# One chunk of gate and up moved from the first stage to the last attention stage, and the last output tile in two column parts

### What does this kernel compute?

```python
xn = layernorm(x)                                   # x: 2 x 4096 x 2048
q, k, v = split(xn @ Wqkv.T + bqkv); q, k = rope(q), rope(k)    # 32 heads of 64
p = softmax([q @ sinks.T, where(|i - j| <= 64, q @ k.T, -inf)] / 8)
s = (p @ [sinks, v]) @ Wo.T + bo
h = silu(xn @ Wgate.T) * (xn @ Wup.T)               # 8192 wide
x = x + s * silu(h @ Wdown.T)
```

### What was edited?

Stage 0 now has one chunk of gate and up and not two: the one that stood ahead of the queries is gone, and the other stands behind the keys as before. Stage 8 has six chunks and not five, so 24 units for its 21 steps. In the last output half tile (output tile 15, second half) the sixteen matmuls of 512 columns become two times sixteen of 256, the second set into a PSUM bank of its own, and VectorE's two passes and the store are done for each part.

```diff
-CHUNKS = [2, 4, 2, 2, 2, 2, 2, 2, 5, 41]
+CHUNKS = [1, 4, 2, 2, 2, 2, 2, 2, 6, 41]
...
             out.append(("v", 1, tt))
-        out.extend([("g", 0, 0), ("g", 0, 1), ("u", 0, 0), ("u", 0, 1)])
         for i in range(2):
             out.extend([("q", st, i), ("q", st, i + 2)])
         for i in range(3):
             out.extend([("k", st, i), ("k", st, i + 3)])
-        del halves[0:2]
...
+                if m < 31:
+                    s.dma_start(out=d_out[m // 2, :, (m % 2) * 512:(m % 2) * 512 + 512],
+                                in_=ob[m % 4][:]).then_inc(s_out[m % 4], 16)
+                else:
+                    s.dma_start(out=d_out[15, :, 512:768], in_=ob[3][:, 0:256]).then_inc(s_out[3], 16)
+                    s.wait_ge(s_ob, 33)
+                    s.dma_start(out=d_out[15, :, 768:1024], in_=ob[3][:, 256:512]).then_inc(s_out[0], 16)
...
+                    for part in range(2 if (oc, hf) == (15, 1) else 1):
+                        ln = 256 if (oc, hf) == (15, 1) else 512
+                        for kc in range(16):
+                            if oc == 0 and hf == 0 and kc % 4 == 0:
+                                t.wait_ge(s_ol[kc // 4], 16)
+                            ins = t.matmul((ps_o if part else p)[:, 0:ln], w[:, kc * 128:(kc + 1) * 128],
+                                           o_sb[:, kc, hf * 512 + part * 256:hf * 512 + part * 256 + ln],
+                                           start=(kc == 0), stop=(kc == 15))
+                        ins.then_inc(s_mm, 1)
...
+            def output(m, part, psum, done):
+                oc, hf = m // 2, m % 2
+                cols = slice(256 * part, 512) if m < 31 else slice(256 * part, 256 * part + 256)
+                width = cols.stop - cols.start
+                v.wait_ge(s_mm, done)
+                v.scalar_tensor_tensor(ob[m % 4][:, cols], psum[:, 0:width], bo_pc[:, oc:oc + 1],
+                                       tg[hf][:, cols], OP.add, OP.mult).then_inc(s_free[(NU + 4 * oc + 2 + hf) % 4], 1)
+                v.wait_ge(s_ut[m % 4], 16 * (m // 4 + 1))
+                v.drain()
+                v.tensor_tensor(ob[m % 4][:, cols], ob[m % 4][:, cols], ut[m % 4][:, cols],
+                                OP.add).then_inc(s_ob, 1)
```

More of the change, by code:

```diff
@@ L411, in _ @@
                 s.wait_ge(s_ob, m + 1)
-                s.dma_start(out=d_out[m // 2, :, (m % 2) * 512:(m % 2) * 512 + 512],
-                            in_=ob[m % 4][:]).then_inc(s_out[m % 4], 16)
+                if m < 31:
[5 more added lines that the diff above has]
+                    s.dma_start(out=d_out[15, :, 768:1024], in_=ob[3][:, 256:512]).then_inc(s_out[0], 16)
                 if m + 4 < 32:
@@ L418, in _ @@
                                 ).then_inc(s_ut[m % 4], 16)
-            for i in range(4):
+            s.wait_ge(s_out[0], 144)
+            for i in range(1, 4):
                 s.wait_ge(s_out[i], 128)
@@ L726, in _ @@
                 n = NU + 4 * oc + 2 + hf
-                v.wait_ge(s_mm, NU + 10 * oc + 9 + hf)
                 v.wait_ge(s_gs, m + 1)
@@ L730, in _ @@
                     v.wait_ge(s_out[m % 4], 16 * (m // 4))
[L731 to L735, removed]
+                output(m, 0, bank[n % 4], NU + 10 * oc + 9 + hf)
+            output(31, 1, ps_o, NU + 161)
         @block.scalar
```

### Where does the old version spend its time?

The page is one execution under the profiler, slowest core; times in us unless marked ns, Lnnn a source line. Parts: engine busy times, 40 slices in busy tenths (PEclk is TensorE's granted clock), DMA queues, the critical chain, the costliest instruction groups (busy, mean ns, idle before and its releaser), DMA issues.

```text
span 1942.2 us, 28954 instructions; the slowest of 8 cores (1932.5 to 1942.2 us)
## 1 busy us (share of the span) xinstructions
PE 1905.2 (98%) x10768; PEld 988.5 (51%) x10768; DVE 521.1 (27%) x1530; ACT 387.9 (20%) x999; POOL 137.1 (7%) x263
## 2 busy tenths in 40 slices
PE   4999999999999999999999999999999999999999
PEld 3655556667565665444444444444444444444444
DVE  5445454645555554300001010101010010100101
ACT  2313344434434344400000000000000000000000
POOL 1000000000000000000000000000000000000000
PEclk8999999999999999999999999999999999999999
DMA  8753546463553745354444444444755565555651
GB/s 207 179 99 62 101 68 113 83 121 71 96 102 67 129 83 94 70 98 76 76 76 76 76 76 76 76 76 76 161 110 110 97 121 98 107 112 95 124 99 37
DMA packets 101991, 188.24 MB, mean 97 GB/s; under 512 B 44624, under 2 KB 54224, under 8 KB 100704
## 3 DMA queue, kind: packets, MB, share of 16 engines
q0 software_dynamic: 37184, 134.40, 42.0%
q1 hardware_dynamic: 62368, 47.81, 8.7%
q10 hardware_dynamic: 2304, 4.20, 0.6%
HBM read 294.53 MB, written 12.65 MB: 158 GB/s over the span
## 4 chain that ended last, share of the span: by engine, by line
PE 96%; DMA 2%; ACT 0%; DVE 0%; issue 0%; DVEq 0%; POOL 0%; ACTq 0%; SPq 0%; POOLq 0%
PE bank L471 58%; PE bank L574 23%; PE bank L584 6%; PE bank L464 6%; DMA w<-w_slots 1%; PE ps_t L500 1%; DMA u_tok<-u_ext 1%; PE ps_s L491 1%; PE ps_s L488 1%; PE ps_o L515 0%; PE ps_o L516 0%; PE ps_o L518 0%; PE ps_o L517 0%; PE ps_tr L533 0%; ACT xn_tok L748 0%
## 5 line engine op out<-in xcount | busy, mean ns | idle before, releaser
L471 PE MATMUL bank<-xn,w 128*128 128x512 bf16 (+1 forms) x5376 | 1138.2, 372 | 0.0
L471 PEld LDWEIGHTS bank<-xn,w 128*128 128x128 bf16 x5376 | 521.8, 98 | 572.7 <-issue 2.4
L574 PE MATMUL bank<-h_hi,w 128*128 128x512 bf16 x1312 | 288.4, 379 | 0.0
L436 POOL DMA_DIRECT2D w<-w_slots x252 | 133.1, 530 | 1759.2 <-PE bank L471 1103.0
L574 PEld LDWEIGHTS bank<-h_hi,w 128*128 128x128 bf16 x1312 | 128.4, 98 | 154.8
L670 DVE TENSOR_TENSOR h_hi<-tg,bank 128x512 bf16<-128x512 f32 x82 | 56.4, 688 | 511.5 <-PE bank L471 511.5
L574 PE MATMUL bank<-h_lo,w 128*128 128x512 bf16 x736 | 164.1, 379 | 0.0
L731 DVE SCALAR_TENSOR_TENSOR ob<-bank,bo_sb,tg 128x512 f32<-128x512 f32 x32 | 24.0, 751 | 504.0 <-PE bank L584 504.0
L777 ACT ACTIVATE tg<-bank 128x512 f32<-128x512 f32 x82 | 49.0, 597 | 506.4 <-PE bank L471 506.3
L848 ACT ACTIVATE tg<-bank 128x512 f32<-128x512 f32 x32 | 19.1, 597 | 533.4 <-PE bank L574 533.4
L464 PE MATMUL bank<-w,xn 128*128 128x256 bf16 x1008 | 118.3, 276 | 4.0 <-DMA w<-w_slots 4.0
(11 more groups left out here) (63 smaller groups left out, 970.1 us busy)
## 6 DMA issues: line engine op xcount, KB each, us to landing
w<-w_slots POOLq DMA_DIRECT2D x254, 512.0 KB, 5.6
u_tok<-u_ext SPq DMA_DIRECT2D x9, 1024.0 KB, 12.3
ut<-u_t SPq DMA_DIRECT2D x32, 256.0 KB, 5.4
out_t<-ob SPq DMA_DIRECT2D x32, 256.0 KB, 2.8
k_c<-xr SPq DMA_DIRECT2D x192, 24.0 KB, 2.1
q_pad<-xr SPq DMA_DIRECT2D x128, 32.0 KB, 2.8
o_scr<-o_buf ACTq DMA_DIRECT2D x16, 256.0 KB, 6.0
o_sb<-o_scr SPq DMA_DIRECT2D x4, 1024.0 KB, 15.1
```

The source lines that it names most:

```text
L436: g.dma_start(out=buffers[b][:], in_=d_w[i]).then_inc(s_w[b], 16)
L471: ins = t.matmul(p[:, 0:ln], w[:, kc * 128:(kc + 1) * 128], xn[:, kc, lo:lo + ln], start=(kc == 0), stop=(kc == 15))
L574: ins = t.matmul(pg[hf][:], w[:, ic * 128:(ic + 1) * 128], hid(s * 16 + ic)[:, hf * 512:(hf + 1) * 512], start=(s == 0 and ic == 0), stop= ...
```

### How fast was the old version?

| what | us |
|---|---|
| time, median of 3 runs | 1942.97 (1939.36 to 1944.91) |
| the profiled execution's own time | 1943.71 |
| span of its slowest core (core 1) | 1942.2 |
| spans of its other cores | 1932.5 to 1939.6 |
| TensorE busy with matmuls | 1905.2 (98%) |
| VectorE, ScalarE, GpSimd busy | 521.1, 387.9, 137.1 |
| TensorE's granted clock, mean of core 1 | 0.995 |
| TensorE's share of the chain of work that ended last | 96% |

### What did the forecast say?

TensorE was taken to bound the kernel, its matmuls busy for 98% of the span. Savings of 4.3 us in the last attention stage and 0.7 us at the end gave 1943.0 - 5.0 = 1938.0 us, range 1933.5 to 1942.0 us.

### Faster or slower?

The kernel needs nearly the same time, 0.26% less.

The changed kernel takes 1937.62 us (median of nine runs) against 1942.97 us before. The ratio is 0.9974 with a 95% interval of 0.9964 to 0.9984, about 5.1 us less (3.1 to 7.0).

The account below looks back on a forecast made before the run.

Parts of the forecast that it names:

- The waits of the doubled steps: Last attention stage: TensorE waits for ScalarE's probabilities where two attention steps follow one unit; 24 units remove these waits, saving 2.5 us.
- The sixteen matmuls at a lower clock behind the longest wait: Last attention stage: sixteen matmuls took 5.24 us, the next sixteen 3.45 us, at granted clock 0.89; another 1.8 us saved.
- The first stage, priced at zero: First stage: without the chunk between values and queries, the tables should be there in time; no gain or loss.
- The feared wait of the queries for tables or for relayout: First stage: queries, now straight behind the values, might wait among the stage's loads; twice the 5 us won lost.
- The split end, 0.7 us: Kernel end: with 256 columns left after the last matmul, VectorE's two passes of 0.75 and 0.69 us halve, saving 0.7 us.
- The strongest way to a slower kernel: First stage: queries wait for tables or relayout and TensorE's clock falls again, giving 1948 us; chance of slower 0.05.

### Why was the prediction right?

The prediction was 1938.0 us, against 1937.62 us measured, and its mechanism held. The main cause is that the last attention stage got enough gate and up units for its 21 attention steps: with 20 units, of which 18 count (the first two get no step), three of them were followed by two steps at once, here called doubled steps, and TensorE waited for ScalarE each time; with 24 units none is. On a core whose clock held, the stretch from the first 512-column projection to the down projection fell from 1302.5 to 1298.9 us, and with the sixth chunk taken from stage 1 and nothing else changed it fell to 1298.8 to 1299.0 us (kernel 1936.93 us, ratio 0.9977, 0.9967 to 0.9987). With one chunk less than before in the last attention stage, and so seven doubled steps, it grew to 1308.2 us.

- **The waits of the doubled steps, priced at 2.5 us: right in kind, too small.** They cost 3.6 us (1302.5 - 1298.9). The price was the sum of two rows of the profile's waits; a third, of 0.3 us, was left out, and the three sum to 2.8 us. The rows start at the modelled ends of matmuls; whether that is why they fall short was not tested. The gaps in the chain, from the end of one unit's sixteen matmuls to the start of the next, come closer: one long doubled step costs 1.99 us more than two single ones, a short one 0.61 us, and the last, where a single step and its trailing part take 0.68 us and the doubled one 1.51 us, 0.83 us; together 3.4 us. With seven doubled steps the same prices give 8.6 of the 9.3 us measured (1308.2 - 1298.9), so a small rest is not located.
- **The sixteen matmuls at a lower clock behind the longest wait, 1.8 us: right in size, wrong as a certainty.** In the profile of the kernel before the clock fell on four of eight cores, which took 1304.0 to 1304.3 us for the stretch, and held on the other four through the same waits. The term, 1.4 to 2.0 us by these stretches, counts only in so far as the core that ends last is one of these. After the change no core of the profiled execution had it.
- **The first stage, priced at zero: right.** With the chunk taken out of the first stage and given to the stage without attention the kernel took 1941.38 us, ratio 1.0001 (0.9990 to 1.0012). The feared wait of the queries for tables or for relayout did not come: in the changed kernel ScalarE's first pass over them was held by matmuls alone, and from 85 to 1385 us TensorE shows no wait on any core.
- **The split end, 0.7 us: right in sum, its parts not.** The stretch from the first down projection to the end fell from 556.8 us on most cores to 556.1 us, and with the split end alone it was also 556.1 to 556.2 us. VectorE's two passes, from the start of the first to the end of the second, took 1.53 us over 512 columns and 1.01 us over 256, which saves 0.52 us and not the 0.7 us estimated as half; from there to the end of the span it was 2.43 us with the store of 256 KB and 2.21 us with 128 KB, which adds 0.2 us. The Trainium skill's page "VectorE: DVE Perf Modes", section "The TRN2 errata — SBUF-src ops pay a fixed extra latency per instruction", gives (N + 151)/0.96 ns for an f32 add over N columns and reports it exact at 512 (691 ns) and 2048; at 256 it would give 424 ns, an estimate. The trace agrees at both widths: VectorE's second pass, such an add, took 691 to 694 ns over 512 columns and 424 to 426 ns over 256.

That the forecast gain of 5.0 us met the measured 5.1 us is luck in part, because two misses offset each other: the waits cost about 1 us more than their price, and the fall of the clock counts only where the last core had it. By the stretches the gain is 3.6 + 0.7 = 4.3 us on a core whose clock held and about 6 us on one where it fell, and the measured 5.1 us lies between. Its interval, 3.1 to 7.0 us, holds both, so the times alone can't tell how much the fall counted. The strongest way to a slower kernel, a new wait in the first stage with another fall of the clock, is refuted by the kernel with the first stage alone changed, which was no slower.

### What carries over to other kernels?

When steps of a latency chain are laid between units of matmul work, count steps against units in every stage, the last one with its trailing steps above all: a place with two steps in a row pays the chain's latency, here 0.6 to 2.0 us, and 22 units for 21 steps were enough to hide it. The cure is to move filler that needs no partner from a stage where it covers nothing; a run that gives the filler to a neutral stage and one that takes it from another donor tell the two ends of the move apart. Where a single time is a maximum over cores with unequal starts, measure between landmarks inside each core: here they resolve 0.7 us, where the times of one kernel differ by 3 to 6 us.

### What did the runs show that was not expected?

The same waits did not bring the same clock. Behind the long wait the granted clock fell on 4 of 8 cores with three doubled steps in the kernel before, on 3 of 8 with the split end alone and with the first stage alone changed, which both kept three, and also on 3 of 8 with seven. Each is one execution. With seven doubled steps, three of them long, on core 7 the sixteen matmuls behind the first two long ones took 3.53 and 3.46 us, and only behind the third 4.81 us. In these executions more waits did not bring more falls. What decides whether a core's clock falls behind such a wait stays open.

The start of the first 512-column projection differs between cores by 6.8 to 8.5 us in one execution (72.6 to 80.0 us after, 73.1 to 81.1 us before), and the last core to reach it is not always the same one. No experiment here acts on that, and it is larger than everything the change won.
